# The causal mask of the row maxima: one more matrix product on TensorE, or an addition inside VectorE's maximum

**Trace summary.** How to read it: one execution, slowest core, us unless ns; L and a number is a source line. 1 busy time by engine, 2 the same in 40 slices (tenths; PEclk the granted TensorE clock), 3 DMA queues, 4 the chain that set the end, 5 groups by cost and what they waited for, 6 DMA issues and landing times.

```text
span 3316.3 us, 44490 instructions
## 1 busy us (share of the span) xinstructions
PE 3050.4 (92%) x15376; PEld 1576.7 (48%) x15376; DVE 2023.9 (61%) x3474; ACT 993.4 (30%) x1782; POOL 699.5 (21%) x977
## 2 busy tenths in 40 slices
PE   3799999999999589999999999999999999999998
PEld 3456666656656334443444444444444444444444
DVE  7666676676675555555555656555555555665565
ACT  3465555555555311111111111111111111111112
POOL 3254444454444111101101201101101110210120
PEclk8899999999999899999999999999999999999999
DMA  3332332332334020100100000010010010010002
GB/s 127 96 102 84 89 106 80 96 97 82 102 88 129 13 89 0 38 1 0 38 1 0 21 18 0 0 39 1 0 38 0 0 38 1 0 38 1 0 0 89
DMA packets 93155, 144.74 MB, mean 44 GB/s; under 512 B 6352, under 2 KB 54480, under 8 KB 92880
## 3 DMA queue, kind: packets, MB, share of 16 engines
q1 hardware_dynamic: 93008, 142.64, 13.9%
HBM read 100.67 MB, written 41.94 MB: 43 GB/s over the span
## 4 chain that ended last, share of the span: by engine, by line
PE 58%; DVE 6%; issue 1%; DVEq 0%; ACT 0%; ACTq 0%
PE bank L74 20%; PE bank L76 19%; PE bank L75 19%; DVE mid_lo L1204 3%; DVE mid_hi L1202 2%; DVE mid L1199 1%; DVE x_all L1273 0%; PE bank L1162 0%; DVEq L1198 0%; DVEq L1088 0%; ACT yT L1189 0%; DVEq L1268 0%; DVE acc L1212 0%; DVEq L1273 0%; ACT silu_t L1174 0%
## 5 line engine op out<-in xcount | busy, mean ns | idle before, releaser
L1199 DVE SCALAR_TENSOR_TENSOR mid<-bank,mid_scale,silu_t 128x512 f32<-128x512 f32 x512 | 384.1, 750 | 847.9 <-PE bank L76 847.9
L1170 ACT ACTIVATE silu_t<-bank,g_unscale 128x512 f32<-128x512 f32 x512 | 352.1, 688 | 1776.7 <-PE bank L76 1776.7
L1204 DVE TENSOR_TENSOR mid_lo<-mid,mid_hi 128x512 f16<-128x512 f32 x512 | 444.5, 868 | 17.6
L741 DVE TENSOR_REDUCE row_max<-bank 128x1 f32<-128x128 f32 (+3 forms) x512 | 228.0, 485 | 311.2 <-PE bank L626 309.0
L74 PE MATMUL bank<-hT_hi,w_even 128*128 (+1 forms) x1024 | 394.8, 386 | 16.0 <-ACT silu_t L1174 8.2
L75 PE MATMUL bank<-hT_lo,w_even 128*128 (+1 forms) x1024 | 393.5, 384 | 0.0
L74 PE MATMUL bank<-hT_hi,w_odd 128*128 (+1 forms) x1024 | 393.2, 384 | 0.0
L75 PE MATMUL bank<-hT_lo,w_odd 128*128 (+1 forms) x1024 | 392.3, 383 | 0.0
L76 PE MATMUL bank<-hT_hi,w_even 128*128 (+1 forms) x1024 | 392.3, 383 | 0.0
L76 PE MATMUL bank<-hT_hi,w_odd 128*128 (+1 forms) x1024 | 391.9, 383 | 0.0
L655 PE MATMUL bank<-p,v 128*128 128x512 f32 (+3 forms) x1024 | 314.5, 451 | 12.9 <-POOL p L1014 12.9
(11 more groups left out here) (175 smaller groups left out, 4667.1 us busy)
## 6 DMA issues: line engine op xcount, KB each, us to landing
rows<-qk_split SPq DMA_DIRECT2D x64, 512.0 KB, 2.9
w_even<-rows SPq DMA_DIRECT2D x128, 256.0 KB, 4.4
w_even<-rows SPq DMA_DIRECT2D x128, 128.0 KB, 2.6
w_f<-wg SPq DMA_DIRECT2D x10, 1024.0 KB, 5.0
w_f<-wu SPq DMA_DIRECT2D x10, 1024.0 KB, 7.2
w_f<-wd SPq DMA_DIRECT2D x10, 1024.0 KB, 9.7
x_all<-x SPq DMA_DIRECT2D x8, 512.0 KB, 9.1
x_t<-x SPq DMA_DIRECT2D x8, 512.0 KB, 5.9
```

What stands on the lines that cost most here:

```text
L741: nc.vector.tensor_reduce(row_max[:, h % 2, qt:qt + 1], bank[qt % 2][:, 0:(qt + 1) * P], AX.X, ALU.max).then_inc(max_done, 1)
L1170: nc.scalar.activation(silu_t[:, j % 2], g_bank[j % 2][:], ACT.Silu, scale=g_unscale[:, p:p + 1]).then_inc(silu_done, 1)
L1199: nc.vector.scalar_tensor_tensor(mid32[:, j % 2], u_bank[j % 2][:], mid_scale[:, p:p + 1], silu_t[:, j % 2], ALU.mult, ALU.mult).then_inc( ...
L1204: nc.vector.tensor_tensor(mid_lo[:, j % 2], mid32[:, j % 2], mid_hi[:, j % 2], ALU.subtract).then_inc(mlo_done, 1)
```

**Starting point.**

| | before |
|---|---|
| median of 3 runs | 3312.86 us (3307.04 to 3314.26) |
| the profiled execution | 3318.08 us |
| its span in the trace | 3316.3 us |
| PE busy | 3050.4 us (92%) |
| DVE busy | 2023.9 us (61%) |
| ACT busy | 993.4 us (30%) |
| POOL busy | 699.5 us (21%) |
| mean granted clock of TensorE | 0.966 |

**Computes.**

```python
x = L0_attn_x                                   # (8, 512, 256)
...
h = _layernorm(x, axis=-1) * (1 + ca) + sa
x = x + ga * _L0_attn_ref(h, L0_attn_wqkv, L0_attn_wo)
h = _layernorm(x, axis=-1) * (1 + cb) + sb
x = x + gb * _L0_ffn_ref(h, L0_ffn_Wg, L0_ffn_Wu, L0_ffn_Wd)
...
# inside _L0_attn_ref
q = rope_alternate(q, pos)
k = rope_alternate(k, pos)
q = q / jnp.sqrt(jnp.float32(D)).astype(q.dtype)
logits = jnp.einsum('bqhd,bkhd->bhqk', q, k)
causal = jnp.where(jnp.tril(jnp.ones((s, s), dtype=bool))[None, None], 0.0, NEG_INF).astype(logits.dtype)
probs = jax.nn.softmax(logits + causal, axis=-1)
ctx = jnp.einsum('bhqk,bkhd->bqhd', probs, v).reshape(b, s, H * D)
```

**Modification.** The product of a scaled identity with a mask is gone from each score tile, and so is the scaled identity. The mask becomes a float32 tile of 512 columns whose last 128 hold the causal triangle. VectorE's reduction is replaced by one fused operation for each tile, which adds the mask to the scores, writes the sum to a scratch tile and takes the maximum. VectorE now waits once for each pair of tiles, until the second is there, and then makes a copy of two columns before the pair's two fused operations.

```diff
--- before.py
+++ after.py
@@ -61,7 +61,8 @@
 LOG_EXP_SET = 6
 WOFF = [0, 512, 896, 1152]
 PW = 1280
-MASKED = -2.0 ** 15
+MASKED = -2.0 ** 100
+LOWEST = -2.0 ** 120
 
 
 def flat(ap):
@@ -194,9 +195,8 @@
         gate_rows = sb(attn, "gate_rows", [P, B, C])
         cos_t = sb(attn, "cos_t", [P, S])
         sin_t = sb(attn, "sin_t", [P, S])
-        max_mask = sb(attn, "max_mask", [P, P], F16)
+        max_mask = sb(attn, "max_mask", [P, S])
         neg_ident = sb(attn, "neg_ident", [P, P])
-        ident_unit = sb(attn, "ident_unit", [P, P], F16)
         ident16 = sb(attn, "ident16", [P, P], F16)
         ones15 = sb(attn, "ones15", [P, P], F16)
 
@@ -265,12 +265,9 @@
                     link(nc.gpsimd.memset(neg_ident[:], 0.0))
                     link(nc.gpsimd.affine_select(out=neg_ident[:], in_=neg_ident[:], pattern=[[-1, P]],
                                                  compare_op=ALU.not_equal, fill=-1.0 / MAX_UNIT, base=0, channel_multiplier=1))
-                    link(nc.gpsimd.memset(ident_unit[:], 0.0))
-                    link(nc.gpsimd.affine_select(out=ident_unit[:], in_=ident_unit[:], pattern=[[-1, P]],
-                                                 compare_op=ALU.not_equal, fill=MAX_UNIT, base=0, channel_multiplier=1))
                     link(nc.gpsimd.memset(max_mask[:], 0.0))
 
-                    link(nc.gpsimd.affine_select(out=max_mask[:], in_=max_mask[:],
+                    link(nc.gpsimd.affine_select(out=max_mask[:, S - P:], in_=max_mask[:, S - P:],
                                                  pattern=[[-1, P]], compare_op=ALU.is_ge, fill=MASKED,
                                                  base=0, channel_multiplier=1))
                     link(nc.gpsimd.memset(ones15[:], MAX_UNIT))
@@ -462,6 +459,8 @@
             spare = sb(st, "spare", [P, 2, 2], F16)
             spare32 = sb(st, "spare32", [P, 2])
             row_max = sb(st, "row_max", [P, 2, TT])
+            masked = sb(st, "masked", [P, 2, S])
+            seen = sb(st, "seen", [P, 2])
             neg_max = sb(st, "neg_max", [P, 2, S], F16)
             p32 = sb(st, "p32", [P, 2, PW])
             recip = sb(st, "recip", [P, S])
@@ -621,10 +620,7 @@
                             pe.wait_ge(k_stacked, STACK * (G * b + h // HG + 1))
                         ready(pe, max_done, TT * (H * b + h) + qt - 1)
                         nc.tensor.matmul(bank[qt % 2][:, 0:(qt + 1) * P], q_stack[:, par, i, 0, qt * P:(qt + 1) * P],
-                                         k_stack[:, par, i, 0:(qt + 1) * P], start=True, stop=False)
-
-                        nc.tensor.matmul(bank[qt % 2][:, qt * P:(qt + 1) * P], ident_unit[:], max_mask[:],
-                                         start=False, stop=True).then_inc(s_full, 1)
+                                         k_stack[:, par, i, 0:(qt + 1) * P], start=True, stop=True).then_inc(s_full, 1)
 
                     def scores_kq(b, h, kt):
 
@@ -736,10 +732,12 @@
                     def maxima(b, h, tiles):
 
                         hh = H * b + h
+                        dve.wait_ge(s_full, TT * hh + tiles[-1] + 1)
+                        nc.vector.tensor_copy(seen[:], ln_mul[:, 0, 0, 0:2])
                         for qt in tiles:
-                            dve.wait_ge(s_full, TT * hh + qt + 1)
-                            nc.vector.tensor_reduce(row_max[:, h % 2, qt:qt + 1], bank[qt % 2][:, 0:(qt + 1) * P], AX.X,
-                                                    ALU.max).then_inc(max_done, 1)
+                            w = (qt + 1) * P
+                            nc.vector.tensor_tensor_reduce(masked[:, qt % 2, 0:w], bank[qt % 2][:, 0:w], max_mask[:, S - w:], 1.0, LOWEST,
+                                                           ALU.add, ALU.max, row_max[:, h % 2, qt:qt + 1]).then_inc(max_done, 1)
 
                     def rotate(b, n, what, t, banks=pair):
 
@@ -914,7 +912,8 @@
                     rotate(0, 1, K, 4, ahead_banks[4])
                     rotated_lo(0, 1, Q)
                     rotate_sum(1, K, 4)
-                    maxima(0, 0, range(TT))
+                    maxima(0, 0, (0, 1))
+                    maxima(0, 0, (2, 3))
                     batch(0, True)
                     with dve.Fori(1, B - 1) as b:
                         batch(b, False)
```

**Estimate beforehand.** The prediction took TensorE to bound attention, with the row-maxima chain 0.49 us behind; 0 to +2, +11 and -3 us over three kinds of heads made about +9 us, so 3322 us, range 3300 to 3350.

**Effect.** Change in run time: +0.26%.

| | before | after |
|---|---|---|
| median of 13 runs | 3312.78 us (3304.32 to 3318.29) | 3320.80 us (3314.76 to 3323.51) |
| ratio to before | | 1.0026, 95% interval 1.0017 to 1.0035 |
| span of the profiled execution | 3316.3 us | 3318.6 us |
| matmuls | 15376 | 14864 |
| DVE busy | 2023.9 us | 2068.3 us |

The kernel is 8 us slower: 3320.8 us against 3322 forecast. One profiled execution of each kernel shows less, 2.3 us of span, because the one of before (3318.1 us) lies 5 us above its kernel's median. So the timed runs carry the verdict and the traces the causes.

A forecast was written before the change was run, and what follows sets the result against it.

The forecast's parts named there:

- The product's worth, 26 us: TensorE's queue in attention: 512 mask multiplications removed, about 0.05 us each, 26 us in all, the most there is to win.
- The slack of 0.49 us: Attention, one head: from the end of ScalarE's diagonals at 623.38 to TensorE's next transposed scores at 623.87, 0.49 us.
- the forecast growth of the chain by 0.46 us: Chain of the row maxima: pair wait, copy and fused operations together lengthen it by about 0.46 us a head.
- The wait for both tiles, 0.16 us: VectorE waits for the second tile's product, 0.38 us where the first mask took 0.22, so starts some 0.16 us later.
- The fused operation, 0.07 us more than the plain maximum: VectorE's maxima: 750 ns against 680, +0.07 us each, +0.14 a pair; writing the accumulator out may cost more.
- The copy, 0.16 us: VectorE's tiny copy before a pair's maxima: the fixed part of an operation, about 0.16 us.
- Forecast +9 us: Whole kernel: the sum of the changes over the three kinds of heads, about 9 us slower; expert stage unchanged.
- heads with a projection: About 91 heads with a projection behind the last maxima: slack used up, saving ends in a wait, 0 to +2 us in all.
- heads with nothing or transposes behind their last tiles: About 23 heads with no projection or only transposes behind the last maxima: bound by the chain, +11 us.
- those with an output projection: The 14 heads with an output projection: they keep the gain, -3 us.

**Why the prediction was right.**

**The outcome.** The forecast was 3322 us and slower; the kernel takes 3320.8 us against 3312.8, ratio 1.0026 (1.0017 to 1.0035). The main cause is a gain and a loss that nearly cancel. With the mask product alone taken away the kernel took 3286.4 us, so TensorE's part of the change is worth about 25 us. VectorE's wait for both tiles of a pair brought it to 3291.9 us, and the copy of two columns in front of the maxima to 3316.1: that copy alone costs 24 us. It stands on the chain from the scores over the maxima and the diagonals back to TensorE, and before the change that chain had only a third of a microsecond to spare in a head of 7.2. The direction came out by the mechanism that was forecast; that the number is only 1 us off is luck, as the sum below shows.

**The product's worth, 26 us.** Right: 25 us by the run without it, though only about 22 of them show as shorter heads in the traces.

**The slack of 0.49 us is used up, so the gain ends in a wait.** Right as a mechanism, wrong in both of its sizes. The forecast counted as slack the whole distance from the end of ScalarE's diagonals to TensorE's next product, 0.49 us. But a product that waits for the diagonals starts 0.14 us after their end as well, so the slack was about 0.35 us. The heads say the same: with a projection behind their last score tiles they took 7.20 us, with nothing there, bound by the chain, 6.87, a difference of 0.33. Set against this slack, the forecast growth of the chain by 0.46 us would have made every head with a projection 0.13 us longer, some 12 us more in all. The chain grew by only 0.25 us where the copy ran free (6.87 to 7.12), less than the slack. It binds all the same, since without the product TensorE alone would take 6.98 us; these heads take 7.12 to 7.16. So of the product's 0.22 us a head 0.04 to 0.08 are kept. With the product put back next to the new VectorE code the time rose by only 7 to 9 us.

**The wait for both tiles, 0.16 us.** Nearly right: heads bound by the chain grew from 6.82 to 7.03 us, those with a projection from 6.98 to 7.03, together 5.5 us.

**The fused operation, 0.07 us more than the plain maximum.** Wrong: 683 ns against 680. Its accumulator read of 81 ns follows, but the next maximum starts together with that read (both at 618.27 us in the trace), so only the last read of a pair lies on the chain. With plain maxima in its place the kernel took 3316.1 us, 4.7 less, and the two intervals overlap.

**The copy, 0.16 us.** The size was wrong in both directions. A copy that nothing holds added 0.07 us to a head. But a copy that started while GpSimd ran a subtraction or an addition of two SBUF tiles ended only with it, up to 1.30 us after its start. With its source in PSUM, the same copy took 0.16 us beside the same operation, the chain-bound heads fell from 7.70 to 7.12 us, and the kernel took 3307.8 us, 13 less. The Trainium skill, SBUF — State Buffer, section Who interferes with whom, says that VectorE and GpSimd share a pair of ports, that a copy in a two-port mode takes the pair, and that whichever comes second waits for the whole instruction of the first; VectorE: DVE Perf Modes, section Why PSUM operands drop a tier, says that an operand in PSUM rules such a mode out. By these, the trace agrees: 0.74 us with the source in SBUF, 0.16 with it in PSUM. No run shows in which mode the copy ran, so the ports as the reason rest on the skill; that the hold depends on the source is shown.

**The sum.** Forecast +9 us, measured +8, by terms that made up for each other. By the head times of the two traces, in which the attention stage grew by 3.7 us: heads with a projection were forecast at 0 to +2 us and got about 6 us shorter in all; heads with nothing or transposes behind their last tiles were forecast at +11 us and grew by 13; those with an output projection were forecast at -3 us and came out so. The term that was mis-sized is the chain's growth of 0.46 us for every head: it is 0.25 us where the copy runs free, and 0.7 to 0.8 us where it is held (6.87 to 7.55 or 7.70). The rest of the 8 us isn't in these two traces; the paragraph on the clock takes it up.

**What the trace of before had shown.** The hold was in it already, on another operation of VectorE:

```profile
449.16 2.26 POOL L1027 TENSOR_TENSOR qk_split<-rot,qk_split 128x1024 f16<-128x1024 f32 x1 [0.72 <-ACT qk_split L966]
449.35 2.23 DVE L819 TENSOR_SCALAR xhat<-x_t,mean_var,rstd 128x256 f32<-128x256 f32 x1
```

Of the 32 such operations on 256 columns 26 took 0.40 us each; this one and five more, which began just after GpSimd's, took 2.22 to 2.23. A copy from SBUF to SBUF was about to be put beside the same operations of GpSimd, on the chain that had a third of a microsecond to spare.

**Clock.** The prediction gave it no term, and it may hold a good part of the net result. A slow head of 8.5 to 8.9 us follows a chain-bound one in ten places in the trace of before and in ten in that of after; but the profiled execution of before was one of its longer ones. Over 32 executions of before, made beside the experiments, the mean granted clock was 0.965 to 0.971, and the time fell by about 2.3 us for each 0.001 of it. The 13 executions of after had 0.962 to 0.966, on average 0.004 less than before. The only one of after at 0.966 took 3314.8 us, and the five of before at 0.966 took 3314.7 to 3318.6. So the loss came together with a lower clock; whether the added idle time lowered it is likely, but not shown. Inside the change, in one trace each, there were 2 slow heads with the product gone and VectorE waiting for both tiles, and 9 with the copy added, about 12 us between them. Their cause beyond "more idle time on TensorE just ahead" stays open.

**What stays open.** A kernel with the fused maximum and no copy at all wasn't tried, so how much of the 25 us such a kernel would keep is known only for plain maxima, 3291.9 us.

**What to carry to other kernels.**

Work taken off the busiest engine is worth its time only up to the slack of the chain that runs beside it: read that slack from one period of the timeline, and take off the time that the chain itself needs to hand over to the engine (here 0.47 to 0.50 us less 0.14, in a period of 7.20); periods that the chain binds give the same figure (7.20 less 6.87). Charge to it all that the change puts on that chain, helper operations too. Look in the trace of before for operations that take a multiple of their usual time beside another engine's. In this kernel, a copy put in front of the critical maxima did better with its source in PSUM, out of the way of GpSimd. When parts of a change pull in opposite directions, add them one at a time and read the distance between repeated starts: it shows 0.05 us a head, where the total times barely tell two kernels apart.

**What the runs showed of the hardware.**

- A copy of two float32 columns from SBUF to SBUF on VectorE took 0.15 to 0.17 us alone, and up to 1.30 us when it started during a two-input GpSimd operation (1.27 and 2.1 us long), ending 0.02 us after that operation. From PSUM it took at most 0.16 us.
- In the kernel before, a VectorE operation on 256 float32 columns from SBUF to SBUF took 2.22 to 2.23 us when it started just behind a GpSimd operation of 2.26 us, and 0.40 us otherwise.
- A product that waited for ScalarE's diagonals started 0.14 us after their end.
- The fused add-and-maximum with one operand in PSUM and one in SBUF, its sum written out in float32, took as long as the plain maximum of the same columns: 683 against 680 ns for 512, 548 against 557 for 384, 286 against 290 for 128. The accumulator read of 81 ns overlaps the next operation.
- TensorE's granted clock averaged 0.80 over the 7.8 us that followed idle stretches of 1.13, 0.37 and 1.11 us, and stayed at 1.00 after 0.65, 0.37 and 1.12 us. In the kernel before it averaged 0.81 in the head after 0.38, 0.31 and 1.06 us in one place and stayed at 1.00 after the same in another. The records hold two levels, 1.0 and 0.5.
